# A graph layer and a product-key expert layer on one core: the tile loop written out for all 26 tiles

## Chip, core and metric

The kernel runs on one core of one Trainium2 chip. The metric is the device time of one execution in microseconds (us), from the median of several runs. Engines are called PE (matrix multiply; PEld is its loading of weights), DVE (vector), ACT (scalar), POOL (GpSimd) and SP (which issues the DMAs).

## What is computed

Inputs: x, 3327 x 256 in float32, and adj, 3327 x 3327 in int32 with about eight ones in a row. Two layers, each added to its input:

```
# layer 1: graph
h    = layernorm(x)
mask = (adj > 0);  deg = sum(mask, axis=1)
agg  = mask @ h / max(deg, 1)
out  = concat(h @ W_self + b_self, agg @ W_nb + b_nb) @ W_comb + b_comb
x    = x + relu(out)
# layer 2: experts chosen by product keys, 8 heads, 2 x 128 keys of 128 numbers
h        = layernorm(x)
q        = (h @ W_q) as (2, rows, heads, 128)
sim      = q . keys                       # 2 x rows x heads x 128
sx, sy   = top 16 of sim[0], top 16 of sim[1]
scores, pk = top 16 of (sx[:, None] + sy[None, :])    # 256 sums
hid      = gelu(h . down_embed[pk])
x        = x + sum over heads, k of softmax(scores) * hid * up_embed[pk]
```

## The kernel before

Rows are worked on in T = 26 tiles of 128 (the last has 127). All of layer norm 1 is kept in SBUF as a high and a low half in float16; the adjacency of each tile (1664 KB of int32) is loaded and made a float16 mask. The two layers run as one software pipeline: in step i the engines hold five tiles at different stages, i+4 (mask), i+3 (aggregation on PE, neighbour count on DVE), i+2 (combination, residual x1, layer norm 2), i+1 (similarities on PE, ranking on DVE), i (sums of pairs on POOL, ranking of them on DVE), i-1 (softmax weights), i-2 (output). Steps go from -1 to 26 or 27, by engine.

Each engine has a program of its own, written in the order in which it is to run; no scheduler moves anything. What orders the engines among each other are semaphores: an instruction adds to one when it is done, others wait until it has reached a value such as `4 * t + g + 1`.

- **DVE** ranks. `rank(t, ..., g)` (L754) takes four rows of 128 similarities at a time: MAX8 (L763), MATCH_REPLACE8 (L768), MAX8 (L773). `take(t, ..., h0)` (L780) does the same with the 50 candidate sums (L788, L793, L798, L801). Between them stand `stats` (L843, which waits for x1 of tile i+2), `mean_and_variance` (L847), `count_neighbours` (L739, one instruction of line 741 a step) and the softmax sums.
- **POOL** does, in this order in a step: `fall_top`, `mask_part`, `pairs`, `residual` (L404, x1 = r1 + x), `weigh`, `rstd_of` (L410, three small operations that wait for each other), `normalise_weights`, `sum_heads` (L386, three sums that wait for each other), `scale_by_gelu` (w, L401), `low_of_x2t` (L420, the low half of the turned x2, which the similarities on PE wait for), `fall`, `finish`.
- **ACT** evacuates PSUM, makes the first half of the mask (L518, L524), the exponentials (L571, L576) and, in odd steps, a gelu for two tiles (L566). Gelu and exponential need different tables, so ACT loads a table in each kind of step.
- **PE** does `similar(i+1)` in four groups, with the small products of other stages between them, then `aggregate(i+3)` (26 pieces, high and low half) with `turn_x2(i+2)` (the transpose of x2, L980) after the fourteenth.

`tiles_loop` (L213) runs the steps. Most of them are alike, so it writes out the first and the last ones and puts the middle into a hardware loop over pairs of steps, whose number sits in a register. On DVE, PE, POOL and ACT the loop holds steps 4 to 21, nine rounds; steps -1 to 3 and those from 22 on are written out. SP has seven rounds, 6 to 19. Within the loop, addresses (`bass.ds(t, 1)`) and wait values (`4 * t + g + 1`) are worked out by register instructions from the round's number.

`wait_apart` (L208) makes a wait an instruction of its own: a wait, and an increment of a semaphore that nobody reads. Both written-out and looped steps use it for most waits of POOL and DVE. Other waits are conditions of the instruction that follows them; where one instruction has several, all but one become separate instructions too.

Of the kernel before, what the change touches and what calls it, by code (L numbers as in the profile page):

```python
# [55 lines left out]
def graph_and_experts(nc, x, adj_t, wself_t, wnb_t, wcomb, bcols, bcomb, wq_t, keys_t, down_t, up, out):  # L56
# [11 lines left out]
    with ExitStack() as ctx:  # L68
# [137 lines left out]
        apart_dve, apart_act, apart_pool, apart_pe = sem("apart_dve"), sem("apart_act"), sem("apart_pool"), sem("apart_pe")  # L206
# [24 lines left out]
        def at_least(eng, s, value):  # L231

            if type(value) is not int or value > 0:
                eng.wait_ge(s, value)  # L234
# [5 lines left out]
        def _(sp):  # L240
# [24 lines left out]
            def load_raw(t, b):  # L265
# [3 lines left out]
                sp.dma_start(raw[:, b], adj_t[bass.ds(t, 1)].rearrange("o p c i -> (o p) c i")).then_inc(raw_loaded[b], 16)  # L269

            def load_cur(t, b):
                if type(t) is int and t == 0:
# [4 lines left out]
                sp.dma_start(xs_cur[:, b], xs[:, bass.ds(t, 1), :].rearrange("p o d -> p (o d)")).then_inc(xs_loaded[b], 16)  # L277
                if type(t) is int and t == T - 1:
                    for r0, r1_ in LAST_PARTS:
                        sp.dma_start(x_cur[r0:r1_, b], x[t * P + r0:t * P + r1_, :]).then_inc(x_loaded[b], 16)  # L280
                else:
                    sp.dma_start(x_cur[:, b], x[bass.ds(t * P, P), :]).then_inc(x_loaded[b], 16)

            def store(t, b):
                sp.wait_ge(out_ready, t + 1)
                if type(t) is int and t == T - 1:
                    for r0, r1_ in LAST_PARTS:
                        sp.dma_start(out[t * P + r0:t * P + r1_, :], out_sb[r0:r1_, b]).then_inc(stored[b], 16)
                else:
                    sp.dma_start(out[bass.ds(t * P, P), :], out_sb[:, b]).then_inc(stored[b], 16)  # L290

            def step(i, b, live):
                if live(5):
                    load_raw(i + 5, 1 - b)
                if live(3) and not (type(i) is int and i == -3):
# [15 lines left out]
            tiles_loop(sp, -3, T + 2, (-3, 5), step)  # L311
# [5 lines left out]
        def _(pool):  # L317
# [28 lines left out]
            def pairs(t, b):  # L346

                wait_apart(pool, ranked, 4 * t + 4, apart_pool)
# [756 lines left out]
```

## Time and profile before

| what | us |
|---|---|
| median of 3 runs | 487.36 |
| lowest and highest of the runs | 485.98, 487.54 |
| the profiled execution | 487.83 |
| its span, first to last instruction | 486.1 |
| DVE busy in the span | 452.2 |
| PE busy | 422.0 |
| ACT busy | 342.7 |
| POOL busy | 282.4 |

Busy time counts instructions that compute; register, branch and semaphore instructions don't count. Instructions of DVE overlap a little at their ends, so the pace of a row of them is read from the starts. The timeline gives the start in us from the start of the span, the duration and, in brackets, how long the engine had been idle and what released it.

### The profile page before, as it was taken

How to read it: one execution, taken by the hardware profiler on the slowest of the kernel's cores; microseconds unless marked ns; L12 is line 12 of the kernel's file. 1: busy time of each engine (PE TensorE's matmuls, PEld its weight loads, DVE VectorE, ACT ScalarE, POOL GpSimd, SP SyncE). 2: the span in 40 equal slices, each digit the busy share in tenths (PEclk: the TensorE clock that was granted, in tenths of full speed). 3: DMA queues.
4: the chain of work that ended last, by engine and by line, in shares of the span. 5: the costliest groups of instructions: out<-in, count | busy, mean ns of one | idle time of the engine just before them, and what ended most of it. 6: DMA issues, size and time to landing. Idle time of an engine off the chain costs nothing. (4 is left out here: it accounts for less than half of the span.)

```text
span 486.1 us, 12034 instructions
## 1 busy us (share of the span) xinstructions
PE 422.0 (87%) x2640; PEld 281.3 (58%) x2640; DVE 452.2 (93%) x3171; ACT 342.7 (70%) x557; POOL 282.4 (58%) x592
## 2 busy tenths in 40 slices
PE   0669999899999999999999999999999999995612
PEld 0449667556665667566665676666656676562201
DVE  5846889999999999999999999999999999999983
ACT  1745676787788778877887778877887787744431
POOL 3831233567656665667566765676566756566452
PEclk9989999999999999999999999999999999998855
DMA  8967612443245423442254324541354231000001
GB/s 270 408 243 260 223 53 112 164 162 124 69 158 175 147 60 139 173 169 77 99 173 173 99 85 162 173 137 61 147 173 159 73 135 32 11 13 1 12 11 33
DMA packets 20297, 62.53 MB, mean 129 GB/s; under 512 B 2299, under 2 KB 16686, under 8 KB 16686
## 3 DMA queue, kind: packets, MB, share of 16 engines
q1 hardware_dynamic: 20270, 62.24, 37.0%
q8 instruction: 8, 0.13, 0.1%
q14 instruction: 19, 0.16, 0.1%
HBM read 55.42 MB, written 3.41 MB: 121 GB/s over the span
## 5 line engine op out<-in xcount | busy, mean ns | idle before, releaser
L952 PE MATMUL agg_ps<-hi,mask 128*128 128x257 f16 x676 | 153.6, 274 | 0.0
L951 PE MATMUL agg_ps<-lo,mask 128*128 128x256 f16 x650 | 146.3, 274 | 4.8 <-DVE lo L689 3.1
L554 ACT ACTIVATE sim_sb<-sim_ps,wsim_scale 128x512 f32<-128x512 f32 x104 | 71.2, 684 | 56.8 <-PE sim_ps L993 54.5
L768 DVE MATCH_REPLACE8 rest<-s,sim_sb 128x128 f32<-128x128 f32 x416 | 110.2, 278 | 0.0
L763 DVE MAX8 s<-sim_sb 128x8 f32<-128x128 f32 x416 | 89.7, 279 | 0.8 <-ACT sim_sb L554 0.7
L993 PE MATMUL sim_ps<-wsim_hi,x2t_hi 128*128 128x512 f16 x208 | 80.2, 385 | 11.3 <-POOL x2t_lo L424 10.0
L773 DVE MAX8 s<-rest 128x8 f32<-128x128 f32 x416 | 89.8, 280 | 0.0
L993 PE MATMUL sim_ps<-wsim_lo,x2t_hi 128*128 128x512 f16 x208 | 79.8, 384 | 0.0
L993 PE MATMUL sim_ps<-wsim_hi,x2t_lo 128*128 128x512 f16 x208 | 79.8, 384 | 0.0
L952 PEld LDWEIGHTS agg_ps<-hi,mask 128*128 128x128 f16 x676 | 68.0, 101 | 8.4 <-issue 0.4
L951 PEld LDWEIGHTS agg_ps<-lo,mask 128*128 128x128 f16 x650 | 63.8, 98 | 13.0 <-issue 5.7
L407 POOL TENSOR_TENSOR x<-r,x_cur 128x256 f32 (+1 forms) x26 | 19.2, 738 | 88.7 <-ACT r L537 88.7
L354 POOL TENSOR_TENSOR cand<-s 128x64 f32<-128x64 f32 (+5 forms) x182 | 47.0, 296 | 24.6 <-DVE s L773 24.6
L518 ACT ACTIVATE inv<-raw 128x1280 bf16<-128x1280 int32 x46 | 55.6, 1258 | 0.0
L524 ACT ACTIVATE mask<-inv 128x2560 f16<-128x2560 bf16 x23 | 54.1, 2350 | 0.0
L973 PE MATMUL ob_bank<-wab,lhs 128*128 128x256 f32 x208 | 51.8, 392 | 0.0
L993 PEld LDWEIGHTS sim_ps<-wsim_hi,x2t_hi 128*128 128x128 f16 x208 | 20.4, 98 | 41.4 <-issue 24.7
L973 PEld LDWEIGHTS ob_bank<-wab,lhs 128*128 128x128 f32 x208 | 37.4, 189 | 7.2
L793 DVE MATCH_REPLACE8 rem<-top,cand 128x50 f32<-128x50 f32 x208 | 38.2, 196 | 0.0
L801 DVE MATCH_REPLACE8 rem<-top,rem 128x50 f32<-128x50 f32 x208 | 38.2, 197 | 0.0
L993 PEld LDWEIGHTS sim_ps<-wsim_hi,x2t_lo 128*128 128x128 f16 x208 | 20.6, 99 | 25.2 <-issue 1.1
L768 DVE MATCH_VALUE_LOAD rest<-s,sim_sb 128x8 f32 x416 | 34.0, 82 | 0.0
(115 smaller groups left out, 766.7 us busy)
## 6 DMA issues: line engine op xcount, KB each, us to landing
raw<-in_adj_t SPq DMA_DIRECT2D x26, 1664.0 KB, 7.1
xs_cur<-xs SPq DMA_DIRECT2D x26, 128.0 KB, 6.8
x_cur<-in_x SPq DMA_DIRECT2D x25, 128.0 KB, 6.5
out_x<-out_sb SPq DMA_DIRECT2D x25, 128.0 KB, 5.8
xs<-in_x SPq DMA_DIRECT2D x3, 768.0 KB, 8.8
x<-in_wq_t SPq DMA_DIRECT2D x1, 2048.0 KB, 14.6
x<-in_keys_t SPq DMA_DIRECT2D x1, 1024.0 KB, 16.5
xs<-in_x SPq DMA_DIRECT2D x1, 896.0 KB, 7.1
```

The source lines that it names most:

```text
L354: last = pool.tensor_tensor(o, sx.to_broadcast([P, HEADS, ni, nj]), sy.to_broadcast([P, HEADS, ni, nj]), ALU.add)
L518: act.activation(inv[:, r], raw[:, b, r], ACT.Relu, bias=1.0, scale=-1.0).then_inc(inv_ready, 1)
L524: act.activation(mask[:, b, 0:CA], inv[:], ACT.Relu, bias=1.0, scale=-1.0).then_inc(mask_act, 1)
L554: act.activation(sim_sb[:, b, 4 * g:4 * g + 4], sim_ps[g % 2][:], ACT.Copy, scale=wsim_scale[:, 2:3]).then_inc(sim_ready, 1)
L763: done = [signal(dve.max(best[k][:, 0:8], sim_sb[:, b, q]), sb_) for k, q in enumerate(rows)]
L768: done[k] = signal(dve.match_replace(rest[:, k], best[k][:, 0:8], sim_sb[:, b, q], TAKEN), sb_)
L773: last = dve.max(best[k][:, 8:16], rest[:, k])
L793: n[h] = signal(dve.match_replace(rem1[:, h], top[:, h, 0:8], cand[:, b, h], TAKEN), sb_)
L951: pe.matmul(agg_ps[b][:, 0:D], mask[:, b, c], lo[:, c], start=False, stop=False)
L952: mm = pe.matmul(agg_ps[b][:, 0:D + 1], mask[:, b, c], hi[:, c, 0:D + 1], start=(c == 0), stop=(c == T - 1))
L973: mm = pe.matmul(ob_ps, lhs4[:, q], wab[:, q], start=False, stop=(q == 3))
L993: mm = pe.matmul(sim_ps[g % 2][:].rearrange("p a k -> p (a k)"), lhs[:, k], rhs[:, k, g * 512:(g + 1) * 512], start=(k == 0 and rhs is wsi ...
```

## The change

`tiles_loop` is replaced by `all_tiles`, a plain loop at build time that writes out every step, so that each tile number is a constant. Register arithmetic for addresses and wait values falls away, and with it the jump. `wait_apart` and its four semaphores are gone: every such wait becomes a plain `wait_ge`, a condition of the next instruction, or a separate instruction where that has one already. Nothing else changes: order, arithmetic, buffers and transfers are the same. The built program grows (rows of the listing of the order of instructions, equal ones merged): PE 908 to 2284, DVE 389 to 883, ACT 238 to 540, POOL 275 to 596, SP 85 to 118. The diff, cut to one case of each kind:

```diff
-        def wait_apart(eng, s, value, own):
-
-            eng.wait_ge(s, value)
-            eng.sem_inc(own, 1)
-
-        def tiles_loop(eng, first, last, offsets, step):
-            lo_i = 2 - min(offsets) + (-min(offsets)) % 2
-            n2 = (T - 1 - max(offsets) - lo_i + 1) // 2
-            for i in range(first, lo_i):
+        def all_tiles(first, last, step):
+
+            for i in range(first, last + 1):
                 step(i, i % 2, lambda off, i=i: 0 <= i + off < T)
-            with eng.Fori(lo_i // 2, lo_i // 2 + n2) as pair:
-                step(pair * 2, 0, lambda off: True)
-                step(pair * 2 + 1, 1, lambda off: True)
-            for i in range(lo_i + 2 * n2, last + 1):
-                step(i, i % 2, lambda off, i=i: 0 <= i + off < T)
...
             def stats(t):
-                wait_apart(dve, x1_ready, t + 1, apart_dve)
-                dve.bn_stats(st6b[:], x1[:, bass.ds(t, 1), :].rearrange("p o d -> p (o d)")).then_inc(st_step, 1)
+                dve.wait_ge(x1_ready, t + 1)
+                dve.bn_stats(st6b[:], x1[:, t]).then_inc(st_step, 1)
...
                 def chain(n):
-                    wait_apart(pool, pool_step, 5 * t + n, apart_pool)
+                    pool.wait_ge(pool_step, 5 * t + n)
...
             def residual(t, b):
-                wait_apart(pool, r1_ready, t + 1, apart_pool)
-                wait_apart(pool, x_loaded[b], loads(t, b) + (16 if type(t) is int and t == T - 1 else 0), apart_pool)
-                pool.tensor_tensor(x1[:, bass.ds(t, 1), :].rearrange("p o d -> p (o d)"), r1[:], x_cur[:, b],
+                pool.wait_ge(r1_ready, t + 1)
+                pool.wait_ge(x_loaded[b], loads(t, b) + (16 if t == T - 1 else 0))
+                pool.tensor_tensor(x1[:, t], r1[:], x_cur[:, b],
                                    ALU.add).then_inc(x1_ready, 1)
...
-            tiles_loop(dve, -1, T, (-1, 3), step)
+            all_tiles(-1, T, step)
```

On POOL, from `residual` to the start of `normalise_weights`, in the loop before (ISA and REGISTER_ALU are register work, the names in brackets are the semaphores waited for):

```order
L210 ISA [waits r1_ready]
L407 ISA [waits x_loaded_even]
L407 TENSOR_TENSOR x<-r,x_cur 128x256
L377 TENSOR_TENSOR sel<-e,taken 128x400 [waits e1_ready,taken_ready]
L414 TENSOR_SCALAR veps<-mvb 128x1 [waits x2_ready,mv_ready]
L210 ISA
L416 TENSOR_TENSOR rstd<-veps,neg_half 128x1 [waits veps_step]
L210 REGISTER_ALU
L418 TENSOR_SCALAR shift<-mvb,rstd 128x1 [waits veps_step]
L210 ISA
L382 TENSOR_TENSOR prob<-sel,zrec 128x400 [waits pool_step,zrec_ready]
```

The same place now, where lines 392 to 403 are 407 to 418 of before:

```order
L392 TENSOR_TENSOR x<-r,x_cur 128x256 [waits x_loaded_even,r1_ready]
L362 TENSOR_TENSOR sel<-e,taken 128x400 [waits taken_ready,e1_ready]
L399 TENSOR_SCALAR veps<-mvb 128x1 [waits mv_ready,x2_ready]
L401 TENSOR_TENSOR rstd<-veps,neg_half 128x1 [waits veps_step]
L403 TENSOR_SCALAR shift<-mvb,rstd 128x1 [waits veps_step]
L367 TENSOR_TENSOR prob<-sel,zrec 128x400 [waits zrec_ready,pool_step]
```

The computing instructions keep their order; five rows of register work between them are gone, and of two waits the other one now stands first.

On DVE, in the loop before, from the softmax sums to the variance of tile i+2:

```order
L773 MAX s<-rest 128x8 [waits steps_even] x4
L234 ISA
L815 RECIPROCAL zrec<-zsum 128x8 [waits z_step,pool_step]
L788 MAX top<-cand 128x8 [waits cand_ready,drop_ready,taken_ready]
L788 MAX top<-cand 128x8 x3
L210 REGISTER_ALU
L845 ISA [waits x1_ready]
L845 BN_STATS st6b<-x 128x6
L793 MATCH_REPLACE rem<-top,cand 128x50 [waits steps_even] x4
L849 BN_AGGR mvb<-st6b 128x2 [waits st_step]
```

The same place now:

```order
L758 MAX s<-rest 128x8 [waits steps_even] x4
L800 RECIPROCAL zrec<-zsum 128x8 [waits z_step,pool_step]
L773 MAX top<-cand 128x8 [waits taken_ready,drop_ready,cand_ready]
L773 MAX top<-cand 128x8 x3
L830 BN_STATS st6b<-x 128x6 [waits x1_ready]
L778 MATCH_REPLACE rem<-top,cand 128x50 [waits steps_even] x4
L834 BN_AGGR mvb<-st6b 128x2 [waits st_step]
```

Here too only register work has gone: the address of x1 was worked out after the wait for it, between the wait and BN_STATS.

## Rows read from the trace of the kernel before

**Rows 1.** The page, parts 1 and 2 (busy tenths in 40 slices).

```profile
PE 422.0 (87%) x2640; PEld 281.3 (58%) x2640; DVE 452.2 (93%) x3171; ACT 342.7 (70%) x557; POOL 282.4 (58%) x592
...
DVE  5846889999999999999999999999999999999983
```

**Rows 2.** Records of a line by engine: count, ns min/median/max, first and last.

```profile
L211 POOLq EVENT_SEMAPHORE  x506: 17/17/4244, 43.2 to 478.5; - x169
L211 DVEq EVENT_SEMAPHORE  x328: 21/21/21, 44.5 to 470.0; - x164
```

**Rows 3.** Timeline of DVE, line 741: start us, duration us, engine, line, operation.

```profile
116.99 0.15 DVE L741 TENSOR_SCALAR deg<-agg_ps 128x1 f32<-128x1 f32 x1
...
132.69 0.15 DVE L741 TENSOR_SCALAR deg<-agg_ps 128x1 f32<-128x1 f32 x1
...
243.80 0.14 DVE L741 TENSOR_SCALAR deg<-agg_ps 128x1 f32<-128x1 f32 x1
...
259.53 0.14 DVE L741 TENSOR_SCALAR deg<-agg_ps 128x1 f32<-128x1 f32 x1
...
275.51 0.14 DVE L741 TENSOR_SCALAR deg<-agg_ps 128x1 f32<-128x1 f32 x1
...
418.05 0.14 DVE L741 TENSOR_SCALAR deg<-agg_ps 128x1 f32<-128x1 f32 x1
```

**Rows 4.** Timeline of POOL and DVE around the x1 wait, steps 2 and 12.

```profile
107.88 0.73 POOL L407 TENSOR_TENSOR x<-r,x_cur 128x256 f32<-128x256 f32 x1 [2.58 <-ACT r L537]
...
109.06 0.41 DVE L845 BATCH_NORM_STATS2 st6b<-x 128x6 f32<-128x256 f32 x1
...
266.57 0.73 POOL L407 TENSOR_TENSOR x<-r,x_cur 128x256 f32 x1 [3.02 <-ACT r L537]
...
266.98 0.46 DVE L788 MAX8 top<-cand 128x8 f32<-128x41 f32 x4
267.56 0.43 DVE L845 BATCH_NORM_STATS2 st6b<-x 128x6 f32 x1
```

**Rows 5.** Timeline of POOL, prologue and step 11 (brackets: idle before, releaser).

```profile
11.36 0.28 POOL L332 TENSOR_SCALAR rs<-mv 128x7 f32<-128x7 f32 x1 [0.75 <-DVE mv L676]
11.73 1.55 POOL L334 TENSOR_TENSOR rs<-rs,neg_half 128x7 f32<-128x7 f32 x1
...
253.00 0.19 POOL L414 TENSOR_SCALAR veps<-mvb 128x1 f32<-128x1 f32 x1 [0.66 <-issue]
253.38 0.56 POOL L416 TENSOR_TENSOR rstd<-veps,neg_half 128x1 f32<-128x1 f32 x1 [0.18 <-POOL veps L414]
```

**Rows 6.** Timeline of PE and DVE, 62 to 78 us.

```profile
66.47 0.44 PE L980 MATMUL tp_ps<-ident,x 128*128 128x128 f32 x2 [0.79 <-ACT x L543]
...
69.57 0.16 DVE L741 TENSOR_SCALAR deg<-agg_ps 128x1 f32<-128x1 f32 x1 [2.05 <-PE agg_ps L952]
...
77.63 0.43 DVE L845 BATCH_NORM_STATS2 st6b<-x 128x6 f32<-128x256 f32 x1 [0.25 <-POOL x L407]
```

**Rows 7.** Timeline of DVE and POOL, 451 to 477 us.

```profile
452.03 0.29 DVE L763 MAX8 s<-sim_sb 128x8 f32<-128x128 f32 x1 [0.67 <-ACT sim_sb L554]
...
470.14 0.41 DVE L788 MAX8 top<-cand 128x8 f32<-128x41 f32 x3 [1.81 <-POOL cand L354]
...
476.12 0.28 DVE L810 TENSOR_REDUCE zsum<-e 128x8 f32<-128x128 f32 x1 [1.30 <-ACT e L576]
...
474.29 0.29 POOL L401 TENSOR_TENSOR w<-coef,gelu_all 128x50 f32<-128x50 f32 x1 [0.59 <-POOL coef L395]
...
475.35 0.40 POOL L370 TENSOR_TENSOR drop<-top 128x128 f32<-128x128 f32 x1
```

**Rows 8.** DMA queues, 58 to 130 us (two rows) and 168 to 417 us.

```profile
q8 instruction: 4, 0.07, 0.3%
q14 instruction: 7, 0.06, 0.2%
...
q14 instruction: 1, 0.01, 0.0%
```

More of the change, by code:

```diff
@@ L231, in at_least @@
         def at_least(eng, s, value):
-            if type(value) is not int or value > 0:
+            if value > 0:
                 eng.wait_ge(s, value)
@@ L268, in load_raw @@
                 at_least(sp, mask_rest, t - 1)
[L269 removed]
+                sp.dma_start(raw[:, b], adj_t[t]).then_inc(raw_loaded[b], 16)
             def load_cur(t, b):
[L272 removed]
+                if t == 0:
                     for ready in xs_ready:
@@ L276, in load_cur @@
                 at_least(sp, x1_ready, t - 1)
-                sp.dma_start(xs_cur[:, b], xs[:, bass.ds(t, 1), :].rearrange("p o d -> p (o d)")).then_inc(xs_loaded[b], 16)
-                if type(t) is int and t == T - 1:
+                sp.dma_start(xs_cur[:, b], xs[:, t]).then_inc(xs_loaded[b], 16)
+                if t == T - 1:
                     for r0, r1_ in LAST_PARTS:
@@ L289, in store @@
                 else:
-                    sp.dma_start(out[bass.ds(t * P, P), :], out_sb[:, b]).then_inc(stored[b], 16)
+                    sp.dma_start(out[t * P:(t + 1) * P, :], out_sb[:, b]).then_inc(stored[b], 16)
             def step(i, b, live):
@@ L294, in step @@
                     load_raw(i + 5, 1 - b)
-                if live(3) and not (type(i) is int and i == -3):
+                if live(3) and not (i == -3):
                     load_cur(i + 3, 1 - b)
@@ L310, in _ @@
             spread_bias()
-            tiles_loop(sp, -3, T + 2, (-3, 5), step)
+            all_tiles(-3, T + 2, step)
             sp.wait_ge(stored[0], 8 * T)
@@ L460, in step @@
                     fall(i, b)
-                if type(i) is int and i == T:
+                if i == T:
                     finish(i - 3, 1 - b)
-                if live(-2) and not (type(i) is int and i == T - 1):
+                if live(-2) and not (i == T - 1):
                     finish(i - 2, b)
@@ L475, in _ @@
             pool.wait_ge(mask_rest, 3)
-            tiles_loop(pool, -1, T + 1, (-2, 4), step)
+            all_tiles(-1, T + 1, step)
         @block.scalar
@@ L595, in step @@
                     keep_sim(i + 1, 1 - b, 0)
-                if live(2) and not (type(i) is int and i == -1):
+                if live(2) and not (i == -1):
                     mean(i + 2, b)
@@ L652, in _ @@
                     mean(1, 1)
-            tiles_loop(act, -1, T + 1, (-2, 4), step)
+            all_tiles(-1, T + 1, step)
         @block.vector
@@ L757, in rank @@
                 others = list(others) + [None] * 3
-                wait_apart(dve, sim_ready, 4 * t + g + 1, apart_dve)
-                if type(t) is not int or t > 1:
-                    wait_apart(dve, cand_ready, t - 1, apart_dve)
+                dve.wait_ge(sim_ready, 4 * t + g + 1)
+                if t > 1:
+                    dve.wait_ge(cand_ready, t - 1)
                 rows = range(4 * g, 4 * g + 4)
@@ L944, in aggregate @@
                 for c in range(c0, c1):
-                    if type(t) is int and t == 0:
+                    if t == 0:
                         for g in range(len(GROUPS)):
@@ L985, in similar @@
                 if 0 in gs:
-                    wait_apart(pe, x2lo_ready, t + 1, apart_pe)
+                    pe.wait_ge(x2lo_ready, t + 1)
                 for g in gs:
-                    if type(t) is int and t == 0:
+                    if t == 0:
                         pe.wait_ge(lo_split, g + 1)
@@ L1059, in _ @@
             pe.wait_ge(expert_in, 32)
-            tiles_loop(pe, -1, T + 1, (-2, 3), step)
+            all_tiles(-1, T + 1, step)
 def kernel(x, adj, L0_gnn_W_self, L0_gnn_b_self, L0_gnn_W_nb, L0_gnn_b_nb, L0_gnn_W_comb, L0_gnn_b_comb,
```

61 lines of the change are left out of this document (30 added, 31 removed).

## The prediction

> **What bounds the kernel now.** I read the page's shares and slices first, then the timeline of the busiest engine step by step, then the places where that engine stands idle, and last the waits written as instructions of their own. DVE is busy 93% of the span, PE 87%, and DVE's slices read 9 from the third to the last but one [rows 1]. So the question is never how many instructions go away, but which of them DVE ever waits for.
>
> The steady state can be timed by one instruction that DVE issues once a step, the neighbour count of L741. Between 116.99 and 132.69, in steps that are already written out, a step takes 15.70 us. In the loop the steps come in pairs of unlike length: 243.80 to 259.53 is 15.73, 259.53 to 275.51 is 15.98. Over the 18 steps of the loop (4 to 21), from 132.69 to 418.05, it is 285.36 us, or 15.85 a step [rows 3]. The written-out steps before the loop do the same work, with the same separate waits, under the same adjacency loads. They are the natural experiment that this trace holds.
>
> Where a looped step loses time: statistics of x1 on DVE (L845) wait for x1 from POOL (L407). In written-out step 2, x1 starts at 107.88, takes 0.73 and is there at 108.61, while DVE comes to it at 109.06: 0.45 to spare. In looped step 12 x1 is there at 266.57 + 0.73 = 267.30; DVE's four MAX8 of L788 are over at 266.98 + 0.46 = 267.44, and L845 starts at 267.56, after an idle DVE [rows 4]. The even steps alone show it: in them ScalarE loads a table ahead of its exponentials, which makes x1 late by itself, and register arithmetic and address computation on PE, POOL and DVE use up the slack that is left. Odd steps have it.
>
> **The change, term by term.** It removes three things: the loop with its nine jumps, the register instructions that compute addresses and wait values, and the separate wait instructions (506 on POOL, 328 on DVE) [rows 2]. No arithmetic instruction changes, so DVE's own work stays 15.70 us a step: within it the start-to-start times are set by the instructions, and a separate wait that is already met costs nothing, since the written-out steps hold those too.
>
> Term 1, the loop: 285.36 - 18 x 15.70 = 285.36 - 282.60 = 2.76, so 2.8 us. This is read whole and needs no price for a jump or a register instruction. What is late next once x1 is early? Nothing that DVE waits for: the written-out steps at 15.70 are bounded by DVE alone. Cost of the register instructions and waits elsewhere in the loop: nothing, since DVE covers them.
>
> Price of a separate wait, where it does lie on a path. On POOL, L332 starts at 11.36, runs 0.28, and L334, which waits for it by a condition of its own, starts at 11.73: 0.09 between them. L414 starts at 253.00, runs 0.19, and L416, behind a separate wait, starts at 253.38, 0.18 after [rows 5]. The difference, 0.09, I take as 0.1 us a link. Bounds: 0 (two different shapes, and reported ends may not compare) and 0.18 (the whole gap).
>
> The Trainium skill speaks against this price. Its page "Perfetto Trace Analysis", section "GPSIMD Engine Instruction", says that a span on GpSimd is not to be relied on and that one should take start-to-start times. By that rule the two links above are 0.37 and 0.38 us, of a larger and a smaller operation, and a link might save as little as 0.01. The sum would then be term 1 and little more. I keep 0.1, because the shorter operation should have come sooner, and let the other be a rival.
>
> Term 2, the fill of the pipeline. DVE waits 2.05 us at 69.57 for the counts of tile 2. PE got there late since it stood 0.79 idle before the transpose of x2 (66.47), which waits for the chain statistics, variance, rstd, shift, x2 of tile 1 [rows 6]. Five separate waits lie on it (DVE one, POOL three, ScalarE one): 5 x 0.1 = 0.5, under PE's 0.79, so all of it arrives: 0.5 us. The x1 wait of 0.25 at 77.63 [rows 6] has up to two more links: 0.2. Before 50 us the folding of the weights sets the pace and none of its instructions changes: 0.
>
> Term 3, the drain. At 452.03 DVE waits 0.67 for the first similarities of the last tile [rows 7]. They hang on the same chain plus POOL's sums over heads, which stand ahead of L424 in its order: two waits for its own rstd steps, three for the sums, one ahead of the product with gelu, one for the variance, seven links, 0.7 us; I take the whole wait, 0.7. In the last two steps (DVE waits 1.81 at 470.14 and 1.30 at 476.12) POOL goes through prob, three sums, w (which starts at 474.29 after 0.59 idle) and below before it gives drop at 475.35 [rows 7]. Five links there, and one ahead of the candidates: 0.6. DVE itself has three separate waits in a row at 470.14, which become two and a condition; that runs beside POOL's path and adds nothing to it. Two links after the last product (PE's transpose, POOL's last addition): 0.1, from half to whole of two links.
>
> Sum: 2.8 + 0.5 + 0.2 + 0.7 + 0.6 + 0.1 = 4.9 us. The profiled execution took 487.83, so it would take 482.9. It lies 0.47 above the median of the three runs, 487.36, so the median becomes 482.5.
>
> **Rivals.** First, only term 1 comes (links save nothing, or the ends of the pipeline hang on something else): 487.4 - 2.8 = 484.6. For it speaks that the price of a link rests on unlike shapes; against it, that the gap behind L414, 0.18, returns to the hundredth in this chain.
>
> Second, the links are worth more: the idle 0.59 before w at 474.29 [rows 7] holds some 0.3 beyond a normal gap, and links might save up to 0.18. With some 15 links at 0.15 instead of 0.1 that is 0.8 more, and 0.3: 481.4.
>
> Third, nothing moves: the long even steps come from the table load alone and stay. Then 487.4 less nothing. Against it stands step 2, an even step with the same table load and no idle DVE.
>
> Fourth, slower: the instructions have to be fetched. In the loop, from 168 to 417 us, the trace holds a single fetch (8 KB). In the 72 us from 58 to 130, mostly written-out code, it holds eleven, and their share of 16 engines is 0.3% + 0.2%, which is 0.005 x 16 x 72 = 5.8 us, 0.52 each [rows 8]. The 72 us are 72 / 15.7 = 4.6 steps, so 18 more written-out steps bring 43 fetches. If every fetch for DVE, about a quarter of them, made it stand still: 11 x 0.52 = 5.7 us, and the time is 482.5 + 5.7 = 488.2. It turns slower than before once more than nine or ten of the 43 hold DVE up (4.9 / 0.52). Against it: fetches run in steps 2 and 3 too, beside the same adjacency loads, and these steps are exactly DVE-bound.
>
> On this last case the Trainium skill, "Runtime: NRT & Kernel Launch", section "Instruction fetch mechanics", says that straight code is streamed in blocks ahead of the sequencer, mostly hidden, and that a taken branch may stall on a fetch. By the first half this rival costs nothing and the sum stays 4.9; with all fetches for DVE exposed it would be a loss of 0.8. The trace agrees with the first half in steps 2 and 3; for stalls at the nine jumps it shows no fetch to speak of.
>
> **How the numbers follow.** Forecast (links at 0.1) 0.50; term 1 alone 0.27; more than forecast 0.10; nothing moves 0.07; fetches hold it up 0.06. Predicted is the first: 482.5 us. The range takes the first three with a scatter of some 0.8 us (the runs before lie between 485.98 and 487.54): from 480.7 to 485.5, which leaves out the last two cases and the tails. A change under 0.3% (1.5 us) can't be told from none. Faster than that: 0.50 + 0.27 + 0.10 = 0.87. Within it: 0.07 and the mild end of the fetch case, 0.08. Slower: 0.05.
>
> **What would show it right or wrong.** Term 1: the L741 starts are 15.70 apart in every step from 85 to 430 us, even and odd, with no idle DVE before L845. Links: POOL's gap before L416 falls from 0.18 to about 0.09. Term 2: DVE's wait before the third L741 is about 1.5 instead of 2.05. Term 3: the wait before the similarities of the last tile is gone, and drop of the last tile comes about 5.0 instead of 5.6 us after its candidates. The forecast is wrong if DVE shows idle gaps with nothing that releases them (fetches), if even steps still last 15.98, or if DVE's own instructions come at another pace once POOL's stand closer together.

## The result, and the profile after

The changed kernel takes **482.4 us** (median of four runs, 481.1 to 483.0) against 487.4 for the kernel before (four runs on the same chip, 486.0 to 487.5). The ratio is 0.9902, with a 95% interval from 0.9882 to 0.9922, so the gain is real, and about 5 us. Predicted were 482.5, range 480.7 to 485.5. The profiled execution took 482.98, with a span of 481.2 (before: 487.83 and 486.1). Lines of this kernel stand 15 lower: L741 of before is L726 here, L845 is L830, L763 is L748, L788 is L773, L810 is L795; on POOL L407 is L392, L414 and L416 are L399 and L401, L401 is L386, L370 is L355; on PE L980 is L965.

The page, parts 1 and 2, beside [rows 1]:

```profile
PE 415.9 (86%) x2640; PEld 283.9 (59%) x2640; DVE 450.4 (94%) x3171; ACT 343.6 (71%) x557; POOL 282.0 (59%) x592
...
DVE  5846889999999999999999999999999999999983
```

Not one arithmetic instruction has gone, and the picture is the same. What has gone stands between the instructions. The neighbour count on DVE, once a step (timeline of DVE, as [rows 3]: start, duration, engine, line, operation):

```profile
131.88 0.31 DVE L726 TENSOR_SCALAR deg<-agg_ps 128x1 f32<-128x1 f32 x1
...
257.55 0.31 DVE L726 TENSOR_SCALAR deg<-agg_ps 128x1 f32<-128x1 f32 x1
...
273.25 0.31 DVE L726 TENSOR_SCALAR deg<-agg_ps 128x1 f32<-128x1 f32 x1
...
414.63 0.32 DVE L726 TENSOR_SCALAR deg<-agg_ps 128x1 f32<-128x1 f32 x1
```

The even step that was 15.98 is 15.70. The 18 steps that were the loop take 414.63 - 131.88 = 282.75 us and took 285.36: **2.61 us** from the steady state. The reason can be read around the x1 wait (timeline of POOL and DVE, step 12, as [rows 4]; brackets hold the idle time before and its releaser):

```profile
264.12 0.72 POOL L392 TENSOR_TENSOR x<-r,x_cur 128x256 f32<-128x256 f32 x1 [2.49 <-ACT r L522]
...
264.93 0.66 DVE L773 MAX8 top<-cand 128x8 f32<-128x41 f32 x4
265.31 0.61 DVE L830 BATCH_NORM_STATS2 st6b<-x 128x6 f32<-128x256 f32 x1
```

x1 is there at 264.84, DVE comes to it at 265.31: 0.47 to spare. In the loop it was there at 267.30, only 0.14 before DVE was through with L788, and DVE went on at 267.56, after 0.12 of idleness.

The start of the pipeline (timeline of PE and DVE, as [rows 6]):

```profile
66.13 0.44 PE L965 MATMUL tp_ps<-ident,x 128*128 128x128 f32 x2 [0.43 <-ACT x L528]
...
69.24 0.16 DVE L726 TENSOR_SCALAR deg<-agg_ps 128x1 f32<-128x1 f32 x1 [1.88 <-PE agg_ps L937]
...
76.98 0.43 DVE L830 BATCH_NORM_STATS2 st6b<-x 128x6 f32<-128x256 f32 x1
```

PE's idle time before the transpose of x2 fell from 0.79 to 0.43, the count of tile 2 comes 0.33 earlier, and the x1 wait of 0.25 is gone. POOL's gap between L399 (here at 251.17, 0.19 long) and L401 is now 0.08, as between L332 and L334 of [rows 5]:

```profile
251.17 0.19 POOL L399 TENSOR_SCALAR veps<-mvb 128x1 f32<-128x1 f32 x1 [1.00 <-DVE mvb L834]
251.44 0.55 POOL L401 TENSOR_TENSOR rstd<-veps,neg_half 128x1 f32<-128x1 f32 x1
```

The end (timeline of DVE, the waits from 446 to 473 us, then POOL; as [rows 7]):

```profile
453.90 0.51 DVE L773 MAX8 top<-cand 128x8 f32<-128x41 f32 x4 [0.32 <-ACT taken L567]
465.66 0.51 DVE L773 MAX8 top<-cand 128x8 f32<-128x41 f32 x4 [1.37 <-POOL cand L339]
471.25 0.28 DVE L795 TENSOR_REDUCE zsum<-e 128x8 f32<-128x128 f32 x1 [0.92 <-ACT e L561]
...
469.13 0.29 POOL L386 TENSOR_TENSOR w<-coef,gelu_all 128x50 f32<-128x50 f32 x1
...
470.48 0.40 POOL L355 TENSOR_TENSOR drop<-top 128x128 f32<-128x128 f32 x1 [0.25 <-DVE rem L786]
```

The wait before the last tile's similarities (0.67) is gone, 1.81 became 1.37 and 1.30 became 0.92. From the 25th neighbour count to DVE's last instruction before took 480.24 - 418.05 = 62.19, and now takes 475.35 - 414.63 = 60.72: **1.47 us**. One wait in between is longer than before, 0.32 instead of 0.21; by DVE's starts it takes 0.21 back.

How the 0.44 and the 0.38 come about can be read from the candidates to `drop` (timeline of POOL, before and then now; `drop` stands behind POOL's other work and also needs the top values from DVE):

```profile
467.97 1.80 POOL L354 TENSOR_TENSOR cand<-s 128x128 f32<-128x128 f32 x7 [2.20 <-DVE s L773]
```

```profile
463.83 1.79 POOL L339 TENSOR_TENSOR cand<-s 128x128 f32<-128x128 f32 x7 [2.13 <-DVE s L758]
```

Before, the candidates were there at 467.97 + 1.80 = 469.77, DVE began with them at 470.14 [rows 7], 0.37 later, behind its three separate waits; now they are there at 465.62 and DVE begins at 465.66, 0.04 later. `drop` started 475.35 - 469.77 = 5.58 after the candidates and starts 470.48 - 465.62 = 4.86 after them, and by now it waits 0.25 for DVE: at the end DVE's side comes last and no longer POOL's.

So the 4.87 us of the span come from three stretches: 0.81 up to 131.9 us, 2.61 in the former loop, 1.47 behind it (the sum is 4.89; what follows DVE's last instruction takes 5.84 where it took 5.81).

Instruction fetches more than doubled, and cost next to nothing (part 3 of the page, whole run: packets, MB, share; before there were 8 and 19):

```profile
q8 instruction: 21, 0.34, 0.3%
...
q14 instruction: 41, 0.34, 0.2%
```

### The profile page after: what moved, and what is told of

Same layout as the page of the kernel before. It is cut to its first block, busy times and chain, and to the rows that moved or that the text cites. A ratio compares the mean times of both kernels' runs of the same rounds, so it can differ in the third digit from the quotient of the medians.

```text
span 481.2 us, 10708 instructions
## 1 busy us (share of the span) xinstructions
PE 415.9 (86%) x2640; PEld 283.9 (59%) x2640; DVE 450.4 (94%) x3171; ACT 343.6 (71%) x557; POOL 282.0 (59%) x592
## 3 DMA queue, kind: packets, MB, share of 16 engines
HBM read 55.42 MB, written 3.41 MB: 122 GB/s over the span
## 4 chain that ended last, share of the span: by engine, by line
DVE 40%; POOL 35%; issue 11%; PE 8%; ACT 3%; DMA 1%; POOLq 1%; SPq 0%; DVEq 0%; ACTq 0%
DVE rest L753 8%; DVE s L758 8%; POOL cand L339 7%; DVE s L748 6%; DVE rem L778 5%; POOL prob L367 3%; POOL below L348 3%; POOL mask L422 3%; POOL x2t_lo L409 3%; DVE top L773 3%; POOL sel L376 2%; POOL rstd L401 2%; POOL out_sb L415 2%; PE sim_ps L978 2%; DVE rem L786 2%
## 5 line engine op out<-in xcount | busy, mean ns | idle before, releaser
L753 DVE MATCH_REPLACE8 rest<-s,sim_sb 128x128 f32<-128x128 f32 x416 | 125.4, 426 | 0.0
L758 DVE MAX8 s<-rest 128x8 f32<-128x128 f32 x416 | 105.5, 432 | 0.0
L748 DVE MAX8 s<-sim_sb 128x8 f32<-128x128 f32 x416 | 104.6, 424 | 0.0
L753 DVE MATCH_VALUE_LOAD rest<-s,sim_sb 128x8 f32 x416 | 93.2, 229 | 0.0
L392 POOL TENSOR_TENSOR x<-r,x_cur 128x256 f32<-128x256 f32 x26 | 19.4, 744 | 80.7 <-ACT r L522 80.7
L778 DVE MATCH_REPLACE8 rem<-top,cand 128x50 f32<-128x50 f32 x208 | 45.6, 340 | 0.0
L786 DVE MATCH_REPLACE8 rem<-top,rem 128x50 f32<-128x50 f32 x208 | 45.6, 339 | 0.0
L778 DVE MATCH_VALUE_LOAD rem<-top,cand 128x8 f32 x208 | 37.2, 225 | 0.0
L786 DVE MATCH_VALUE_LOAD rem<-top,rem 128x8 f32 x208 | 37.0, 224 | 0.0
```

The lines of the kernel that those rows point to most:

```text
L748: done = [signal(dve.max(best[k][:, 0:8], sim_sb[:, b, q]), sb_) for k, q in enumerate(rows)]
L753: done[k] = signal(dve.match_replace(rest[:, k], best[k][:, 0:8], sim_sb[:, b, q], TAKEN), sb_)
L758: last = dve.max(best[k][:, 8:16], rest[:, k])
L778: n[h] = signal(dve.match_replace(rem1[:, h], top[:, h, 0:8], cand[:, b, h], TAKEN), sb_)
L786: last = dve.match_replace(rem2[:, h], top[:, h, 8:16], rem1[:, h], TAKEN)
```

## Experiments

Writing out and separate waits can be set engine by engine. Runs 1 to 10 are made from the kernel before with two settings (9 has one edit more; 11 and 12 start from the changed kernel):

```diff
+WRITTEN = (...)   # engines whose steps are all written out
+APART = {...}     # per engine: "always", "never", "loop" (only inside the loop), "triple"
 def wait_apart(eng, s, value, own):
+    if mode == "never" or (mode == "loop" and type(value) is int):
+        eng.wait_ge(s, value)
+        return
     eng.wait_ge(s, value)
     eng.sem_inc(own, 1)
 def tiles_loop(eng, first, last, offsets, step):
+    if name(eng) in WRITTEN:
+        for i in range(first, last + 1):
+            step(i, i % 2, lambda off, i=i: 0 <= i + off < T)
+        return
```

Their lines stand 15 higher than before (L741 is L756, L845 is L860). Medians can't part effects of a few tenths. What the argument rests on is therefore read from the traces, in four stretches that DVE's instructions mark: from the scale of the folded weights (L724 of before) to the count of tile 2 ("fill"), from there to the next count, the 18 steps from the 7th to the 25th count ("loop region"), and from there to DVE's last instruction ("drain"). All in us:

| kernel | median | ratio (95%) | fill | next count | loop region | drain |
|---|---|---|---|---|---|---|
| before | 487.1 to 487.5 | | 19.35 | 16.00 | 285.36 | 62.19 |
| changed | 482.43 | 0.9902 (0.9882 to 0.9922) | 18.99 | 15.68 | 282.75 | 60.72 |
| 1: all written out, waits apart | 483.50 | 0.9932 (0.9913 to 0.9952) | 19.34 | 16.00 | 282.85 | 61.39 |
| 2: loop, waits apart only in it | 484.54 | 0.9959 (0.9943 to 0.9975) | 18.99 | 15.69 | 286.15 | 60.08 |
| 3: DVE written out | 484.71 | 0.9951 (0.9933 to 0.9969) | 19.34 | 16.00 | 283.93 | 61.69 |
| 4: POOL written out | 485.15 | 0.9950 (0.9933 to 0.9967) | 19.34 | 16.00 | 283.53 | 61.56 |
| 5: PE written out | 485.32 | 0.9961 (0.9943 to 0.9979) | 19.36 | 15.99 | 283.41 | 61.72 |
| 6: DVE and POOL written out | 484.78 | 0.9945 (0.9926 to 0.9965) | 19.35 | 15.99 | 282.87 | 61.71 |
| 7: changed, POOL's waits apart | 483.12 | 0.9919 (0.9898 to 0.9940) | 19.22 | 15.88 | 282.62 | 61.58 |
| 8: changed, DVE's waits apart | 483.30 | 0.9919 (0.9890 to 0.9949) | 19.10 | 15.80 | 282.89 | 60.81 |
| 9: before, POOL's code shifted | 486.40 | 0.9990 (0.9974 to 1.0006) | 19.35 | 15.99 | 285.39 | 61.96 |
| 10: all written out, waits tripled | 555.33 | 1.1385 (1.1354 to 1.1416) | 20.74 | 16.60 | 334.86 | 71.80 |
| 11: changed, last candidates shared | 482.20 | 0.9887 (0.9861 to 0.9913) | 18.99 | 15.68 | 282.60 | 60.01 |
| 12: changed, again | 482.69 | 0.9910 (0.9892 to 0.9929) | 18.99 | 15.69 | 282.63 | 60.71 |

**1 and 2: the two halves of the change.**

```diff
-WRITTEN = ()
+WRITTEN = ("sp", "pool", "act", "dve", "pe")      # 1; APART "always" for all
---
-APART = always
+APART = {"dve": "loop", "act": "loop", "pool": "loop", "pe": "loop"}      # 2; WRITTEN = ()
```

> All five engines' loops written out, every separate wait instruction kept. Theory A (the loop and the separate waits are two causes that add up, the loop acting in the even steps and the waits only in fill and drain): of the 4.9 us of the whole change 2.6 to 2.8 come, so 484.7 us; neighbour counts on DVE 15.70 us apart in every step; POOL's gap ahead of the rstd power 0.18; the drain after the last neighbour count is as long as before. Rival B (the separate waits slow the steady state too, since without them a step took 15.65 and not 15.70): steps stay at 15.70 here and reach 15.65 only without the waits; 484.7 or up to 1 us more. Rival C (writing out alone brings it all): 482.5 and steps of 15.65.

> The loop stays on all engines, with its separate waits inside the loop; only in the steps that are written out anyway (before and behind the loop) the waits become conditions of the instructions. Theory A: fill 0.6 to 0.8 and drain 1.4 earlier, loop region 285.4 us as before: 487.4 - 2.1 = 485.3. Rival C (the ends gain only because the code ahead of them is written out): 487.4.

The first and the last count of the loop region, timeline of DVE in 1:

```profile
132.27 0.15 DVE L756 TENSOR_SCALAR deg<-agg_ps 128x1 f32<-128x1 f32 x1
...
415.12 0.14 DVE L756 TENSOR_SCALAR deg<-agg_ps 128x1 f32<-128x1 f32 x1
```

They are 282.85 apart, 15.71 a step, even and odd: the loop term comes whole from writing out. Fill and next count stay at 19.34 and 16.00 in 1 and fall to 18.99 and 15.69 in 2, as in the changed kernel: those come whole from the waits. So theory A holds for these, and rival B (waits slow the steady state) falls. The drain is the first miss: 1 was to leave it as it was, and it is 0.80 shorter; 2 was to take 1.4, and takes 2.11. The second miss is the loop region of 2, which was to stay at 285.4 and takes 286.15. Its odd steps last mostly 15.81 to 15.85 where they lasted 15.71 to 15.74, and in the one read closely, behind the 16th count, the statistics of x1 start 0.08 later against the count, as do the similarities on PE and x1 itself. Why is not shown. DVE's waits of the drain in 1 and then in 2 tell which are whose:

```profile
449.08 0.87 DVE L778 MAX8 s<-sim_sb 128x8 f32<-128x128 f32 x4 [0.66 <-ACT sim_sb L569]
466.70 0.51 DVE L803 MAX8 top<-cand 128x8 f32<-128x41 f32 x4 [1.80 <-POOL cand L369]
472.39 0.29 DVE L825 TENSOR_REDUCE zsum<-e 128x8 f32<-128x128 f32 x1 [1.01 <-ACT e L591]
```

```profile
466.94 0.51 DVE L803 MAX8 top<-cand 128x8 f32<-128x41 f32 x4 [1.37 <-POOL cand L369]
472.52 0.29 DVE L825 TENSOR_REDUCE zsum<-e 128x8 f32<-128x128 f32 x1 [0.92 <-ACT e L591]
```

The 0.67 before the similarities and 1.81 to 1.37 belong to the separate waits. Of the third, 1.30, some 0.29 goes in 1 too, though no wait left there. That had a cause of its own (run 9). The wait of 0.21 before the next to last tile's top values (L788 of before) is absent in 1 and in 2; by DVE's starts this and a similarity wait near it are the other 0.5 of the 0.80. It is a wait for ScalarE's TAKEN marks (L582 of before), which stand in its order behind copies of similarities from PE. In the changed kernel the copy ahead of them starts 35.15 us after the 25th count, in 2 it starts 33.70 after it. The half clock (0.5, which is 1.2 GHz) is granted for 6.83 us in before and in 1, from 28.7 us and from 27.1 us after the 25th count; in 2 it is granted for 3.41 us only. So the drains of these runs differ by up to 0.6 us by this wait, apart from what their edits do, and a gain of some tenths is read from the single waits and not from the sum.

**3 to 6: whose register work makes x1 late?**

```diff
+WRITTEN = ("dve",)            # 3
+WRITTEN = ("pool",)           # 4
+WRITTEN = ("pe",)             # 5
+WRITTEN = ("dve", "pool")     # 6; APART "always" in all four
```

> Only DVE's loop is written out, separate waits kept; SP, POOL, ACT and PE keep loop and registers. Theory A1 (in even steps it is POOL's and PE's register work that makes x1 late): DVE still stands idle ahead of the statistics of x1 and even steps last 15.9 to 16.0; 486.5 to 487.4. Rival A2 (it is DVE's own register work, between the arrival of x1 and the statistics and ahead of each wait): the loop region falls by most of 2.6 us; 484.8 to 485.3.

> Only POOL's loop is written out, separate waits kept. Theory A1: x1 comes some 0.15 us sooner (the gap ahead of its addition was 0.43 against 0.27 us), so even steps fall from 15.98 to 15.83 and the time by 9 x 0.15 = 1.3, to 486. Rival A2 (DVE's own register work): 487.4, even steps unchanged.

> Only PE's loop is written out, separate waits kept. The trace with POOL alone written out had no wait for x1 left in even steps (even steps 15.77), the one with DVE alone had a wait that is half as long (15.84). Theory D (x1's lateness is made on POOL and on DVE's own side; PE works ahead): even steps stay at 15.97, loop region 285.3, 487.1 us. Rival E (PE's register work delays the transposes and the combination from which x1 is made): even steps fall to 15.85 or less, loop region 284.3 or less, 486 us.

> DVE's and POOL's loops written out, those of PE, ACT and SP kept, separate waits kept. Theory D: the two engines hold the whole of the loop term, steps of 15.71 even and odd, loop region 282.8 to 282.9 as with all five written out, 483.5 to 484. Rival E (PE and ACT hold part of it): even steps of 15.75 or more.

The loop regions are in the table. The end of x1's addition and the statistics in an odd step of before (13), then in step 12 with DVE written out (3), timeline of POOL and DVE:

```profile
282.32 0.73 POOL L407 TENSOR_TENSOR x<-r,x_cur 128x256 f32 x1 [2.79 <-ACT r L537]
...
283.30 0.43 DVE L845 BATCH_NORM_STATS2 st6b<-x 128x6 f32 x1
```

```profile
265.72 0.73 POOL L422 TENSOR_TENSOR x<-r,x_cur 128x256 f32 x1 [3.01 <-ACT r L552]
...
266.59 0.43 DVE L860 BATCH_NORM_STATS2 st6b<-x 128x6 f32<-128x256 f32 x1
```

Of the 2.5 us that all five engines bring, DVE alone brings 1.43, POOL alone 1.83, PE alone 1.95. Runs 3 and 4 fit neither of their theories: DVE alone was to bring next to nothing or most of the 2.6, POOL alone 1.3 or nothing. Together the three would be 5.2; so the parts overlap, as they must where several engines feed one wait. The start-to-start times inside an even step say how. In before, from DVE's last MAX8 of L788 to the statistics of x1 takes 0.16 to 0.22 more than in an odd step, and 0.03 to 0.09 more are lost where DVE enters its next four rows, by its own registers and the jump. With POOL or PE written out the first is gone but for traces, and the second stays (even steps mostly of 15.75 to 15.79, the first of each 15.88 and 15.90); with DVE written out the second is gone and the first is halved (15.82 to 15.88); with DVE and POOL both are gone (15.69 to 15.74, but for 15.78 and 15.80). DVE's half is its own register work between x1 and the statistics: in before they start 0.26 behind the end of x1's addition [rows 4], with DVE written out 0.14 (266.59 - 266.45). In odd steps of before it is 0.25 (283.30 - 283.05), so these had no slack either; they only lost 0.01 to 0.03 by it. My theory for 5, that PE works ahead and doesn't matter, is wrong: PE's register work, ahead of the transposes from which x1 is made, costs x1 as much as POOL's own. DVE and POOL alone are enough nevertheless (282.87): x1 need only be early enough.

**7 and 8: whose separate waits cost the fill and the drain?**

```diff
+WRITTEN = ("sp", "pool", "act", "dve", "pe")     # both; all "never" would stand for the changed kernel
+APART = {"dve": "never", "act": "never", "pool": "always", "pe": "never"}    # 7
+APART = {"dve": "always", "act": "never", "pool": "never", "pe": "never"}    # 8
```

> Everything written out as in the changed kernel, but POOL keeps its 506 separate waits; DVE, ACT and PE have theirs as conditions. Theory (the price sits in POOL's links, 0.1 us each): of the 0.35 us in the fill most comes back, the wait ahead of the last tile's similarities is 0.3 to 0.6 again and POOL's last product comes 0.1 later; 483.2 to 483.5 us. Rival (the links of DVE, ACT and PE count as much): at most half of it comes back, 482.9 or less.

> Everything written out, only DVE keeps its 328 separate waits. Theory: DVE's link on the way from x1 to the statistics and to the variance costs 0.1 us in the fill, nothing in the steady state, up to 0.2 in the drain: 482.6 to 482.9 us, steps of 15.70. Rival (separate waits on DVE cost DVE time in every step, some 13 of them each): 13 x 0.02 x 26 = 7 us more.

Against the changed kernel POOL's waits bring back 0.23 of 0.36 in the fill and 0.20 of 0.32 at the next count, DVE's 0.11 and 0.12. The fill's chain has three links on POOL and one on DVE: 0.08 and 0.11 each. In the drain POOL's bring back 0.86, of which DVE's first wait is (timeline of 7):

```profile
448.82 0.87 DVE L778 MAX8 s<-sim_sb 128x8 f32<-128x128 f32 x4 [0.38 <-ACT sim_sb L569]
```

and DVE's 0.09. But DVE's 0.09 hides a price, as its wait for the TAKEN marks was shorter here (0.21 against 0.32) and DVE had ranked the last tile 0.23 sooner after the 25th count. The last tile shows it (timeline of POOL and DVE in 7, then in 8):

```profile
464.61 1.80 POOL L369 TENSOR_TENSOR cand<-s 128x128 f32<-128x128 f32 x7 [2.20 <-DVE s L788]
471.69 0.40 POOL L385 TENSOR_TENSOR drop<-top 128x128 f32<-128x128 f32 x1
```

```profile
463.94 1.80 POOL L369 TENSOR_TENSOR cand<-s 128x128 f32<-128x128 f32 x7 [2.13 <-DVE s L788]
466.10 0.51 DVE L803 MAX8 top<-cand 128x8 f32<-128x41 f32 x4 [1.70 <-POOL cand L369]
470.92 0.40 POOL L385 TENSOR_TENSOR drop<-top 128x128 f32<-128x128 f32 x1 [0.59 <-DVE rem L816]
```

From the candidates to `drop` it takes 471.69 - 466.41 = 5.28 with POOL's separate waits, 470.92 - 465.74 = 5.18 with DVE's, and 4.86 with neither. In 8 DVE starts 0.36 behind the candidates, by three waits in a row, where it starts 0.04 behind them in the changed kernel. Each side alone keeps `drop` late; only without the waits of both does it come 0.4 sooner.

Both loop regions lie within 0.14 of the changed kernel's. Run 7's median, 483.1, lies 0.1 under the 483.2 to 483.5 expected; the median of 8, 483.3, lies over its 482.6 to 482.9, but its four runs go from 482.0 to 484.5, and the span of its trace is 481.6, 0.4 over the changed kernel's.

**9: the 0.29 us that no wait explains.** POOL stood 0.59 before its last product with gelu in [rows 7]; at this place all other versions but 3 and 5, whose POOL code is that of before, show 0.30 with separate waits (0.68 with tripled ones) and 0.08 without.

```diff
+for _ in range(20):
+    wait_apart(pool, filled, 6, apart_pool)
 pool.wait_ge(filled, 6)
 pool.affine_select(...)
```

> The kernel before with 20 met waits more at the start of POOL's program, where POOL is idle; nothing else differs, but all of POOL's later code lies 20 instructions further on. In before and with DVE alone written out POOL stands 0.29 us more before its last product with gelu than in all other versions, with nothing that releases it. Theory F (that stall belongs to the place of the code in memory): it is gone or has moved, the wait before the last sum over the top values is 1.02 instead of 1.30, and the time is 0.3 us less, 486.8. Rival G (it belongs to leaving the loop): it stays, 1.30, and 487.1.

Timeline of POOL, then of DVE, in 9 (lines 17 higher than before):

```profile
474.05 0.29 POOL L418 TENSOR_TENSOR w<-coef,gelu_all 128x50 f32<-128x50 f32 x1 [0.30 <-POOL coef L412]
...
475.89 0.29 DVE L827 TENSOR_REDUCE zsum<-e 128x8 f32<-128x128 f32 x1 [1.02 <-ACT e L593]
```

Theory F holds: 20 instructions more at the start of POOL's program, and the stall at its end is gone, with all else alike; the drain is 0.23 shorter, with the loop kept. It belongs to where the code lies. The median, 486.4 against 487.3 with an interval that takes in 1, doesn't show it by itself. What confirms it is that the same stall stands elsewhere in the four runs with POOL written out and its waits apart (1, 4, 6 and 7, which share POOL's code): each time at the 12th of the 25 products, where DVE doesn't wait for it (timeline of POOL, 1 and 7):

```profile
271.74 0.28 POOL L416 TENSOR_TENSOR w<-coef,gelu_all 128x50 f32<-128x50 f32 x1 [0.59 <-POOL coef L410]
```

```profile
271.88 0.27 POOL L416 TENSOR_TENSOR w<-coef,gelu_all 128x50 f32<-128x50 f32 x1 [0.59 <-POOL coef L410]
```

In all seven traces (before, 3, 5 and these four) a fetch of 8 KB starts 0.51 to 0.87 us after the product does. So the stall and a fetch go together, but this fetch starts too late to be what POOL waited for. What POOL waits for there stays open.

**10: the price of a separate wait, and how far it can be hidden.**

```diff
+APART = {"dve": "triple", "act": "triple", "pool": "triple", "pe": "triple"}      # all written out
 eng.wait_ge(s, value)
 eng.sem_inc(own, 1)
+for _ in range(2):
+    eng.wait_ge(s, value)
+    eng.sem_inc(own, 1)
```

> Everything written out and each separate wait given three times in a row, all but the first already met. Measured so far in the trace: with one separate wait at each place against none, tile 2's count comes 0.35 us later, the next count 0.32, the drain 0.5 to 0.7, and the steady state not at all. Theory (a price for each instruction, hidden by DVE in the steady state as long as x1 has its slack of 0.45 us): tile 2's count 0.7 later than with one wait, the next 0.5 to 0.7, the drain 1.0 to 1.4 longer, steps of 15.71 in odd steps and 15.7 to 15.9 in even ones: 485.5 to 487.5 us. Rival (a second wait that is already met costs nothing, the price is one of waking up): 483.5 us, everything as with one.

The chain of rstd on POOL with one separate wait (1) and with three (10), timeline of POOL:

```profile
251.40 0.19 POOL L429 TENSOR_SCALAR veps<-mvb 128x1 f32<-128x1 f32 x1 [0.82 <-issue]
251.78 0.55 POOL L431 TENSOR_TENSOR rstd<-veps,neg_half 128x1 f32<-128x1 f32 x1 [0.18 <-POOL veps L429]
```

```profile
263.29 0.19 POOL L429 TENSOR_SCALAR veps<-mvb 128x1 f32<-128x1 f32 x1 [1.26 <-DVE mvb L864]
263.86 0.56 POOL L431 TENSOR_TENSOR rstd<-veps,neg_half 128x1 f32<-128x1 f32 x1 [0.38 <-POOL veps L429]
```

The gap is 0.08, 0.18 and 0.38 with none, one and three: **0.10 us for each**, for the two that are surely met (the second and third) as for the first. The rival (a met wait is free) falls. But my expectation of 485.5 to 487.5 fell as well: 555.3. Steps grew from 15.71 to 334.86 / 18 = 18.60. The table of waits says where DVE then stands (sum, times, longest; us):

```profile
DVE s L778 <- ACT sim_sb L569: 46.0, 24, 3.5
DVE top L803 <- issue: 9.6, 24, 2.7
```

and the costliest groups which engine is behind it (last field: idle before, releaser):

```profile
L569 ACT ACTIVATE sim_sb<-sim_ps,wsim_scale 128x512 f32<-128x512 f32 x104 | 71.2, 684 | 93.4 <-PE sim_ps L1008 93.4
L1008 PE MATMUL sim_ps<-wsim_hi,x2t_hi 128*128 128x512 f16 x208 | 80.6, 388 | 45.2 <-POOL x2t_lo L439 45.2
```

DVE waits for ScalarE, this for PE, and PE for POOL's x2t_lo. POOL has 506 / 26 = 19.5 separate waits a step, and two more of each are 39 x 0.10 = 3.9 us in an engine with 282.0 / 26 = 10.8 us of work a step. I had looked at the slack of x1 alone (0.45) and not at the sum over POOL's step, from which the similarities hang. The waits of all engines were tripled at once, so POOL's part of what follows is read from this chain and not tried alone. Here 0.10 us, invisible in the steady state when it comes once, is 2.9 us a step (18.60 - 15.71) when it comes three times.

**11 and 12: a version that goes further.** The longest wait left in the drain is DVE's 1.37 for the last tile's candidates. DVE can form some of them itself:

```diff
 def pairs(t, b):                            # POOL
-    for i0, ni, nj in RECTS:
+    for i0, ni, nj in RECTS[:3 if t == T - 1 else None]:
 def take(t, b, sb_, h0, *others):           # DVE
     if h0 == 0:
+        if t == T - 1:
+            pairs_here(t, b)                # RECTS[3:], behind ranked; signals last_pairs
+            dve.wait_ge(last_pairs, 1)
```

> The changed kernel, but of the last tile's candidates DVE forms the last four groups itself, in the 1.37 us in which it waits for POOL's seven. Theory (the drain ends by the chain from candidates to top values on DVE): the wait ahead of the last tile's top values falls to 0.1 to 0.2 us beside 0.5 us of own work, all behind it comes 0.7 earlier: 481.7 us. Rival (POOL's sums and products of the tile before are as late and take over): the wait moves to the sum over the top values, less than 0.3 gained, 482.2.

> The changed kernel once more, beside the version above on the same chip: 482.4 us. Its trace also tells how far one execution stands from another in the drain: by theory the wait of 0.32 us ahead of the next to last tile's top values comes with where TensorE's half clock begins against the work, and is absent where that begins earlier or lasts shorter.

Timeline of DVE and POOL in 11:

```profile
463.77 1.00 POOL L341 TENSOR_TENSOR cand<-s 128x128 f32<-128x128 f32 x3 [2.13 <-DVE s L762]
464.14 0.71 DVE L778 TENSOR_TENSOR cand<-s 128x32 f32<-128x32 f32 x4
...
464.89 0.51 DVE L794 MAX8 top<-cand 128x8 f32<-128x41 f32 x4
```

The wait of 1.37 is filled, the drain falls from 60.72 and 60.71 (changed, twice) to 60.01. These 0.71 us are what was expected of the trace, and the rival (the wait moves to the sum over the top values) falls, as that wait stays at 0.91. The medians, 482.2 and 482.7 in the same session where 481.7 was expected, don't part the two versions by themselves.

The changed kernel again (12) gives 482.7, and its loop region and drain repeat within 0.12 and 0.01. It shows the wait before the next to last tile's top values again, 0.33. Where the half clock lasts 6.83 us, it starts 28.4, 28.7, 28.7 and 28.8 us after the 25th count in changed, 12, before and 9 (waits of 0.32, 0.33, 0.21 and 0.21), and 27.1 in 1 and 3 (no wait); between (27.6 to 28.3) the wait is 0 to 0.21 in no strict order. That speaks for a part of the clock, but no run sets the clock alone, so it stays an association.

## Why the prediction was right, and where it was not

The forecast was 482.5, measured 482.4; the forecast of the profiled execution was 482.9, measured 482.98. The mechanism was right for the loop and in the main for the fill and the drain; that the sum agrees to a tenth is luck, as the terms show:

- **Term 1, the loop: 2.8 forecast, 2.61 measured** (2.51 in run 1). The natural experiment was the right one: steps written out ran at 15.70, and all of them do now, but for one of 15.83 and a few at 15.65. The mechanism (x1 late in even steps only, by register work on PE, POOL and DVE) is borne out by runs 3 to 6, each of the three having a share. Not said ahead: part of the loss was DVE's own at the entry to its next rows, some 0.05 a pair. Wrong was that odd steps have slack: their statistics too started 0.25 behind x1, at the edge. That the table load is what makes even steps differ was read, not tried.
- **The price of a link: 0.1 us.** Run 10 gives 0.10 for each further one on POOL; the fill gives 0.07 to 0.11. The rule from "Perfetto Trace Analysis" of the Trainium skill, section "GPSIMD Engine Instruction", which by start-to-start times made it 0.01, was a sound caution about two unlike shapes. With one shape it can be settled: from L414 to L416 the starts were 253.38 - 253.00 = 0.38 apart with one separate wait, and 251.44 - 251.17 = 0.27 without. By start-to-start times too the link is 0.1.
- **Term 2, the fill: 0.5 + 0.2 forecast, 0.33 + 0.32 measured.** The five links brought 0.36, as PE's idle time says (0.79 to 0.43), 0.07 each and not 0.1; DVE's wait before the third count fell only from 2.05 to 1.88 and not to about 1.5, because DVE itself reached it 0.16 earlier. The x1 wait was worth its whole 0.25 and some more. The mechanism was right; the first size was too large, the second too small. The 0.81 up to 131.9 us holds 0.16 more, from three written-out steps of 15.65 to 15.66 that took 15.70 to 15.71 before. In 12, the same kernel, they take 15.69 to 15.70, so this part is scatter.
- **Term 3, the drain: 0.7 + 0.6 + 0.1 forecast, 1.47 measured**, but made up otherwise. The wait for the similarities went whole (0.67). The last two waits fell by 0.44 and 0.38, 0.82 together where 0.6 was said, for 0.29 of it is the stall of run 9 and no link. The other 0.53 were to come from five links of POOL, with DVE's three separate waits adding nothing. In fact those three cost DVE 0.33 behind the candidates (0.37 against 0.04), and with POOL's stall gone the two sides stood within 0.1 of each other (5.28 in run 7, 5.18 in run 8): POOL's five links alone would have brought 0.1, and DVE's waits had to go too for the 0.4 that came. The last 0.1, behind the last product, is not in the trace: after DVE's last instruction before takes 5.81 and after 5.84. And 0.21 went back at the wait for the TAKEN marks.
- **Two steps failed.** One is "that runs beside POOL's path and adds nothing to it", said of DVE's three waits in a row (see above, 0.33). The other is the reading of the gap of 0.59 before w. It went into the rival "links are worth more", with 0.3 to come if links were dear. The 0.3 did come, but links cost 0.1; it was a stall by the place of the code. The total was hit since this gain, 0.29, makes up for links that brought less in the fill, for the last 0.1 and for the wait that grew.
- **Rival 1** (term 1 alone, 484.6) is what run 1 was built to show. Its median is 483.5, but three of its six executions took 482.8 to 482.9 and three 484.1 to 484.8, so the stretches say more: fill, next count and drain are 0.35 + 0.32 + 0.67 = 1.34 longer than in the changed kernel, and some 0.6 more of the links' gain in the drain went back there at the wait for the TAKEN marks. So links bring some 1.9 us, the loop 2.6, and the stall 0.3 with either half.
- **Rival 4, fetches.** 62 instead of 27 packets over the run, so 35 more, where I had worked out 43. Visible on DVE is one place in the whole execution, the step from 163.30 to 179.13, of 15.83. Where the rival said that each would cost 0.52 on DVE, none of them did. What the Trainium skill says in "Runtime: NRT & Kernel Launch", section "Instruction fetch mechanics", that straight code is streamed ahead and mostly hidden, agrees with that. The one stall that cost time, 0.29, was in the kernel before, in its straight code behind the loop; in run 1, written out, it stands where DVE doesn't wait for it.

## To carry to other kernels

A kernel that is bound by one engine still loses time by register work and waits on the others, if they feed a wait whose slack is small: look for steps of unlike length, find the wait that only the long ones have, and compare with steps of the same kernel that run without the loop. Count separate waits at 0.1 us each along every chain that is exposed (fill, drain), and sum them over an engine's step in the steady state: one each was hidden here, three each made the kernel 15% slower (555.3 against 483.5). Shares of several engines in one late wait don't add: either PE or POOL alone brought most of the loop's gain here (1.95 and 1.83 of 2.5). And where two engines' chains meet in one wait, count both: at the last tile the waits of POOL's side and of DVE's had to go together to bring 0.4, each alone 0.1 or less.

## What the runs showed of the hardware that I had not expected

- Code that is the same can run 0.29 us slower by its place in memory. 20 instructions ahead of it moved the stall away (run 9), and four runs with the same POOL code had it at one and the same place.
- The executions of one kernel fall 1.6 us apart, together with the clock early on. In twelve traces a half clock is granted for 3.41 us at about 33 us, and the first scale of the weights comes at 49.8 to 50.3 us; in 12 and 2 it isn't, and the scale comes at 48.6. Parts 2 of 12 (first) and of the changed kernel, and the scale of the weights in their DVE timelines:

```profile
PEclk9999999999999999999999999999999999999765
...
48.59 0.16 DVE L709 TENSOR_SCALAR wsim_scale<-up_ps 128x1 f32<-128x1 f32 x1 [1.23 <-PE up_ps L1041]
```

```profile
PEclk9989999999999999999999999999999999999865
...
50.25 0.16 DVE L709 TENSOR_SCALAR wsim_scale<-up_ps 128x1 f32<-128x1 f32 x1 [1.23 <-PE up_ps L1041]
```

- DVE's reported durations drift within an execution, without any change of pace. The four MAX8 of L748 start 0.19 apart throughout, but their mean duration in the changed kernel is 424 ns over the run against 279 before (costliest groups of the changed kernel):

```profile
L748 DVE MAX8 s<-sim_sb 128x8 f32<-128x128 f32 x416 | 104.6, 424 | 0.0
```

It was so in 12 and 11 too (368 and 359), and in 1 it wasn't (273). Where a duration grows and the starts stay 0.19 apart, the starts are to be believed.
